# Input layouts, load order and small-tensor packing in a two-layer attention and expert kernel

### What does this kernel compute?

```python
# layer 0: gated long convolution, kv[i,j,h] = k[h,i]*v[h,j], by FFT along the 256 columns
y = irfft(rfft(kv) * rfft(ssm_kernel))[..., :L]
out = einsum('bijhl,bhil->bjhl', y + kv * D, q)          # k = v = ctx, q = layernorm(x)
x = x + out
# layer 0: experts
aff = sigmoid(xn @ wa); topk_p, topk_i = top_k(aff, 2)    # xn = layernorm(x)
expert(e) = (gelu(xn @ g[e] + gb[e]) * (xn @ w1[e] + b1[e])) @ w2[e] + b2[e]
x = x + xn + sum(shared experts) + sum(top-2 routed, weighted)
# layer 1: masked cross attention, q from layernorm(x), k and v from ctx
amap = softmax(mask * (q k / sqrt(8)) - (1 - mask) * 1e6) * mask
x = x + amap v
# layer 1: ternary feed-forward
h = square(relu(xn @ ternary(W_fc).T))
x = x + rmsnorm(h) @ ternary(W_proj).T
```

### What was edited?

The host writes `x`, `ctx`, the Toeplitz chunks and the experts so that each load reads one contiguous block. Seven small tensors (query, key and value weights, gate and up biases, router weights, D, query and key biases, mask columns) come as one table `small` of 474 columns by one load; `mask_all` is read from rows repeated on the host. `x` is loaded from SyncE's queue, second. The first four experts are loaded ahead of the small mask and bias transfers. Two refills of expert weights stand ahead of the mask spills, one ahead of the fills, the others behind them. ScalarE clears the value tile before the spread queries, and rounds the router's weights before the first four experts. GpSimd makes the low parts of the first four experts before the mask steps. TensorE runs 18 pairs of filler matmuls at the start instead of 14, and the value projection in two halves, before and after the first transpose.

```diff
@@ tiles
-    wqkv = sb("wqkv", [P, 3, P])
-    bqk = sb("bqk", [P, 2])
+    small = sb("small", [P, SMALL])
+    wqkv = small[:, 0:3 * P].rearrange("p (n c) -> p n c", n=3)
+    bcol = small[:, AT_BCOL:AT_WA].rearrange("p (n e) -> p n e", n=2)
+    wa = small[:, AT_WA:AT_D].rearrange("p (k e) -> p k e", k=KB)
+    dcol = small[:, AT_D:AT_BQK]
+    bqk = small[:, AT_BQK:AT_MASK]
+    mask_col = small[:, AT_MASK:SMALL].rearrange("p (k b) -> p k b", k=KB)
...
@@ SyncE
             sp.dma_start(ctx_t[:, :, :], a["ctx_t"]).then_inc(ctx_t_in, DMA)
+            sp.dma_start(x_all[:, :, :], a["x"]).then_inc(x_in, DMA)
             def toeplitz_load(c):
-                hs = slice(TH * c, TH * c + TH)
-                sp.dma_start(tmat[:, hs, :], a["toeplitz"][:, hs, :]).then_inc(toep_in[c], DMA)
+                sp.dma_start(tmat[:, TH * c:TH * c + TH, :], a["toeplitz"][c]).then_inc(toep_in[c], DMA)
+            def weights_load(j):
+                if j >= WR:
+                    sp.wait_ge(used, j - WR + 1)
+                sp.dma_start(w_raw[:, j % WR, :], a["experts"][j]).then_inc(w_in[j % WR], DMA)
             toeplitz_load(0)
-            sp.dma_start(ctx[:, :].rearrange("p (b l) -> p b l", b=B), a["ctx"].rearrange("b p l -> p b l")).then_inc(ctx_in, DMA)
+            sp.dma_start(small[:, :], a["small"]).then_inc(small_in, DMA)
+            sp.dma_start(ctx[:, :], a["ctx"]).then_inc(ctx_in, DMA)
             toeplitz_load(1)
             toeplitz_load(2)
             toeplitz_load(3)
+            for j in range(WS):
+                weights_load(j)
             sp.dma_start(mrow[:, :], a["mask"]).then_inc(mrow_in, DMA)
-            for dst, src in ((wqkv[:, :, :], "wqkv_t"), (bqk[:, :], "bqk"), (mask_col[:, :, :], "mask_col")):
-                sp.dma_start(dst, a[src]).then_inc(kv_in, DMA)
-            sp.dma_start(bv[:, :], a["bv"].rearrange("(o c) -> o c", o=1)).then_inc(kv_in, DMA)
-            weights_load(0)
-            weights_load(1)
-            for dst, src in ((wa[:, :, :], "wa"), (bcol[:, :, :], "bcol"), (b2[CT:CT + NE, :], "b2")):
-                sp.dma_start(dst, a[src]).then_inc(small_in, DMA)
-            sp.dma_start(mask_all[:, :], bass.AP(a["mask"].tensor, 0, [[0, P], [1, BL]])).then_inc(mask_in, DMA)
-            for j in range(2, WR):
+            sp.dma_start(bv[:, :], a["bv"].rearrange("(o c) -> o c", o=1)).then_inc(bv_in, DMA)
+            sp.dma_start(b2[CT:CT + NE, :], a["b2"]).then_inc(b2_in, DMA)
+            sp.dma_start(mask_all[:, :], a["mask_rows"]).then_inc(mask_in, DMA)
+            for j in range(WS, WR):
                 weights_load(j)
             sp.wait_ge(convolved, CONV_PAIRS)
...
+            for j in range(WR, WR + 2):
+                weights_load(j)
             sp.wait_ge(aug_step, AUG_STEPS)
...
             sp.dma_start(aug_dram[:, 1, 0], aug[:, 1, 0, :]).then_inc(aug_out, DMA)
+            weights_load(WR + 2)
             sp.wait_ge(kz_clear, 2)
             sp.wait_ge(aug_out, (2 * NSLOT + 1) * DMA)
...
-            for j in range(WR, NE):
+            for j in range(WR + 3, NE):
                 weights_load(j)
@@ GpSimd: the ones of vo and the low parts of experts 0 to 3 move ahead of this
+            for j in range(WS):
+                weights_low(j)
...
+            pool.wait_ge(mrow_in, DMA)
             then(nc.gpsimd.tensor_scalar(mwork[:, 0, :], mrow[:, :], -NEG, None, ALU.mult))
@@ ScalarE
-            act.dma_start(x_all[:, :, :], a["x"].rearrange("b p l -> p b l")).then_inc(x_in, DMA)
-            act.dma_start(dcol[:, :], bass.AP(a["D"].tensor, 0, [[0, P], [1, H]])).then_inc(d_in, DMA)
...
+            clear(vo[:, :, :, :].rearrange("p b k v -> p (b k v)"), vo_clear)
             for m in range(CONV_PAIRS):
                 keep_spread(m)
+            act.wait_ge(small_in, DMA)
+            nc.scalar.copy(wa_high[:, :, :], wa).then_inc(wa_ok, 1)
+            nc.scalar.mul(wqkv[:, 0, :], wqkv[:, 0, :], SCALE).then_inc(wq_scaled, 1)
+            nc.scalar.mul(bqk[:, 0:1], bqk[:, 0:1], SCALE).then_inc(wq_scaled, 1)
             for j in range(WS):
                 weights_high(j)
-            clear(vo[:, :, :, :].rearrange("p b k v -> p (b k v)"), vo_clear)
             clear(qs[MAX_AT:P].rearrange("p a l -> p (a l)").bitcast(F32), cleared)
-            act.wait_ge(small_in, 3 * DMA)
-            nc.scalar.copy(wa_high[:, :, :], wa[:, :, :]).then_inc(wa_ok, 1)
-            act.wait_ge(kv_in, 4 * DMA)
-            nc.scalar.mul(wqkv[:, 0, :], wqkv[:, 0, :], SCALE).then_inc(wq_scaled, 1)
-            nc.scalar.mul(bqk[:, 0:1], bqk[:, 0:1], SCALE).then_inc(wq_scaled, 1)
             act.wait_ge(kv_done, 1)
@@ TensorE
-            keep_warm(14, 0)
+            keep_warm(18, 0)
...
-            attention_values()
+            attention_values(range(2))
             turn(1, 0, x_turned, 6)
+            attention_values(range(2, B * KB))
             turn(1, 1, x_turned, 6)
```

More of the change, by code:

```diff
@@ L84 @@
 AUG_STEPS = 3 + 2 * 5
+AT_BCOL = 3 * P
+AT_WA = AT_BCOL + 2 * NE
+AT_D = AT_WA + KB * E
+AT_BQK = AT_D + H
+AT_MASK = AT_BQK + 2
+SMALL = AT_MASK + KB * B
 ROUTE_STEPS = 5
@@ L172, in build_in @@
     rstd = sb("rstd", [P, 4, B, 1])
-    wqkv = sb("wqkv", [P, 3, P])
-    bqk = sb("bqk", [P, 2])
+    small = sb("small", [P, SMALL])
[5 more added lines that the diff above has]
+    mask_col = small[:, AT_MASK:SMALL].rearrange("p (k b) -> p k b", k=KB)
     bv = sb("bv", [1, P])
     mask_all = sb("mask_all", [P, BL])
-    mask_col = sb("mask_col", [P, KB, B])
-    dcol = sb("dcol", [P, H])
     qkf = sb("qkf", [P, BL])
@@ L205, in build_in @@
     w_low = sb("w_low", [P, WS, WU], F32R)
-    wa = sb("wa", [P, KB, E])
-    bcol = sb("bcol", [P, 2, NE])
     b2 = sb("b2", [P, L])
@@ L265, in build_in @@
     aug_dram = scratch("aug_dram", (B, 2, 1 + NSLOT, L))
-    ctx_in, x_in, pick_in, ctx_t_in, d_in, kv_in, small_in, mrow_in, mask_in = (
-        sem(n) for n in ("ctx_in", "x_in", "pick_in", "ctx_t_in", "d_in", "kv_in", "small_in", "mrow_in", "mask_in"))
+    ctx_in, x_in, pick_in, ctx_t_in, small_in, bv_in, b2_in, mrow_in, mask_in = (
+        sem(n) for n in ("ctx_in", "x_in", "pick_in", "ctx_t_in", "small_in", "bv_in", "b2_in", "mrow_in", "mask_in"))
     toep_in = [sem(f"toep_in{c}") for c in range(H // TH)]
@@ L467, in _ @@
                     conv_outer(nc.gpsimd, 1, k, b, kv2_ok)
[L469 to L485, removed]
             pool.wait_ge(vo_clear, 1)
@@ L502, in _, with then @@
                 weights_low(j)
+            steps = [0]
+            def then(ins):
+                steps[0] += 1
+                ins.then_inc(aug_step, 1)
+                pool.wait_ge(aug_step, steps[0])
+            pool.wait_ge(mrow_in, DMA)
+            then(nc.gpsimd.tensor_scalar(mwork[:, 0, :], mrow[:, :], -NEG, None, ALU.mult))
+            then(nc.gpsimd.tensor_scalar(mwork[:, 1, :], mrow[:, :], -1.0, 1.0, ALU.mult, ALU.add))
+            then(nc.gpsimd.memset(aug[:, 1, 0, :], 1.0))
+            for t in range(2):
+                for n in range(3):
+                    then(nc.gpsimd.tensor_copy(aug[:, t, 1 + n, :], mwork[:, t, :]))
+                    if n < 2:
+                        then(nc.gpsimd.tensor_tensor(mwork[:, t, :], mwork[:, t, :], aug[:, t, 1 + n, :], ALU.subtract))
+            assert steps[0] == AUG_STEPS
             pool.wait_ge(mask_in, DMA)
@@ L778, in _ @@
                 norm_mean(dve, 0, b)
-            dve.wait_ge(d_in, DMA)
+            dve.wait_ge(small_in, DMA)
             dve.wait_ge(head_ok, 1)
-            nc.vector.tensor_tensor(head_d[:, :], head_of[:, :], dcol[:, :], ALU.mult).then_inc(head_ok, 1)
+            nc.vector.tensor_tensor(head_d[:, :], head_of[:, :], dcol, ALU.mult).then_inc(head_ok, 1)
             dve.wait_ge(head_ok, 2)
@@ L812, in _ @@
             dve.wait_ge(wa_ok, 1)
-            nc.vector.tensor_tensor(wa_low[:, :, :], wa[:, :, :], wa_high[:, :, :].bitcast(F32), ALU.subtract).then_inc(wa_ok, 1)
+            nc.vector.tensor_tensor(wa_low[:, :, :], wa, wa_high[:, :, :].bitcast(F32), ALU.subtract).then_inc(wa_ok, 1)
             def conv_add(b):
@@ L1130, in attention_keys, with attention_values @@
             def attention_keys():
-                pe.wait_ge(kv_in, 4 * DMA)
+                pe.wait_ge(small_in, DMA)
                 pe.wait_ge(ctx_in, DMA)
                 nc.tensor.matmul(bank[:, KEY_BANK, :], wqkv[:, 1, :], ctx[:, :], start=True, stop=True).then_inc(kv_done, 1)
-            def attention_values():
+            def attention_values(blocks):
                 pe.wait_ge(const_ok, 3)
-                nc.tensor.matmul(bank[:, VALUE_BANK, :], one_row[:, :], bv[:, :].rearrange("o (n c) -> o n c", n=1).broadcast_to([1, B * KB, P]),
-                                 start=True, stop=True)
-                for n in range(B * KB):
+                pe.wait_ge(bv_in, DMA)
+                if blocks[0] == 0:
```

(21 more changed lines are left out.)

### Where does the old version spend its time?

How to read it: one execution, slowest core, us unless ns; L and a number is a source line. 1 busy time by engine, 2 the same in 40 slices (tenths; PEclk the granted TensorE clock), 3 DMA queues, 4 the chain that set the end, 5 groups by cost and what they waited for, 6 DMA issues and landing times.

```text
span 164.5 us, 3755 instructions; the slowest of 8 cores (160.8 to 164.5 us)
## 1 busy us (share of the span) xinstructions
PE 135.5 (82%) x1026; PEld 97.6 (59%) x1026; DVE 109.4 (66%) x227; ACT 96.3 (59%) x186; POOL 70.8 (43%) x119
## 2 busy tenths in 40 slices
PE   6459999715999999999987449999799998699861
PEld 4356667303999898999865326454343433678651
DVE  3570736362445555899999674888777887865972
ACT  4712457823596299957310405446988799866840
POOL 3009770891027557999801960132324310100730
PEclk9987999975599999999999975999999999999999
DMA  4798795792106546656121000000000000000001
GB/s 96 168 356 272 133 266 214 251 306 108 48 12 195 140 142 154 160 178 193 52 74 56 16 0 0 0 0 4 0 4 2 2 0 4 2 4 0 0 2 64
DMA packets 6777, 15.12 MB, mean 92 GB/s; under 512 B 1398, under 2 KB 3205, under 8 KB 6405
## 3 DMA queue, kind: packets, MB, share of 16 engines
q1 hardware_dynamic: 6341, 14.61, 29.7%
q10 hardware_dynamic: 416, 0.27, 0.7%
HBM read 14.21 MB, written 0.67 MB: 90 GB/s over the span
## 4 chain that ended last, share of the span: by engine, by line
PE 41%; issue 15%; ACT 13%; DVE 13%; SPq 8%; DMA 7%; DVEq 1%; ACTq 0%
PE bank L1179 9%; DMA w_raw<-in_experts 7%; PE bank L1285 6%; PE bank L1217 5%; PE bank L1270 5%; PE bank L1310 4%; PE bank L1332 3%; SPq L387 3%; DVE x_all L870 2%; ACT work L707 2%; DVE xn L337 2%; PE bank L1295 2%; DVE y L1047 1%; DVE front L935 1%; DVE t_sum L926 1%
## 5 line engine op out<-in xcount | busy, mean ns | idle before, releaser
L498 POOL TENSOR_TENSOR w_low<-w_raw,w_high 128x512 fp32r<-128x512 f32 x18 | 23.3, 1308 | 14.8 <-ACT w_high L574 14.6
L986 DVE TENSOR_REDUCE mx<-bank 128x2 f32<-128x512 f32 x32 | 21.1, 687 | 6.9 <-PE bank L1285 6.5
L1179 PE MATMUL bank<-x_high,w_high 128*128 128x256 f32 x72 | 23.5, 327 | 0.3 <-DVE y L860 0.3
L1179 PE MATMUL bank<-x_low,w_high 128*128 128x256 f32 x72 | 20.9, 290 | 0.0
L1179 PE MATMUL bank<-x_high,w_low 128*128 128x256 f32 x72 | 20.8, 289 | 0.0
L1217 PE MATMUL bank<-w_raw,y 128*128 128x256 f32 x72 | 18.5, 381 | 2.0 <-DVE x_all L870 1.8
L707 ACT ACTIVATE work<-bank 128x512 f32<-128x512 f32 x32 | 17.2, 603 | 2.3 <-PE bank L1310 1.8
L1179 PEld LDWEIGHTS bank<-x_high,w_high 128*128 128x128 f32 x72 | 14.4, 200 | 1.8 <-issue 1.4
L1217 PEld LDWEIGHTS bank<-w_raw,y 128*128 128x128 f32 x72 | 12.3, 188 | 3.9 <-issue 2.9
L633 ACT ACTIVATE gl<-bank,bcol 128x256 f32<-128x256 f32 x18 | 8.5, 475 | 10.4 <-PE bank L1179 10.1
L1179 PEld LDWEIGHTS bank<-x_low,w_high 128*128 128x128 f32 x72 | 14.4, 200 | 0.3
(11 more groups left out here) (194 smaller groups left out, 314.0 us busy)
## 6 DMA issues: line engine op xcount, KB each, us to landing
w_raw<-in_experts SPq DMA_DIRECT2D x18, 384.0 KB, 3.6
front<-in_toeplitz SPq DMA_DIRECT2D x4, 512.0 KB, 9.8
front<-in_w_fc SPq DMA_DIRECT2D x1, 1024.0 KB, 7.0
front<-in_w_proj SPq DMA_DIRECT2D x1, 1024.0 KB, 9.9
pick_q<-in_pick_q SPq DMA_DIRECT2D x1, 576.0 KB, 10.9
att_k_dram<-kpart SPq DMA_DIRECT2D x3, 128.0 KB, 3.1
kz<-att_k_dram SPq DMA_DIRECT2D x2, 192.0 KB
x_all<-in_x ACTq DMA_DIRECT2D x1, 256.0 KB, 5.4
```

What stands on the lines that cost most here:

```text
L498: nc.gpsimd.tensor_tensor(w_low[:, s, :], w_raw[:, j % WR, 0:WU], w_high[:, s, :].bitcast(F32), ALU.subtract).then_inc(w_low_ok, 1)
L986: nc.vector.tensor_reduce(mx[:, u, i % KB, :, i // KB], bank[:, g % 3, :].rearrange("p (e s) -> p e s", e=2), AX_X, ALU.max).then_inc(redu ...
L1179: mm = nc.tensor.matmul(o, w[:, j % WS, c], xs[:, k, :], start=(k == 0 and n == 0), stop=(k == KB - 1 and n == 2))
```

### How long did it take before?

| | |
|---|---|
| time, 3 runs | 164.66, 166.52, 167.0 us; median 166.52 |
| the profiled execution | 166.04 us, span of its slowest core 164.5 us |
| spans of the 8 cores | 160.8 to 164.5 us |
| PE busy | 135.5 us (82%) |
| DVE busy | 109.4 us (66%) |
| ACT busy | 96.3 us (59%) |
| POOL busy | 70.8 us (43%) |
| DMA | 15.12 MB in 6777 packets, mean 92 GB/s |
| chain that ended last | PE 41%, issue 15%, ACT 13%, DVE 13%, SPq 8%, DMA 7% |

### What did the forecast say?

TensorE's convolution was taken to set the pace up to about 27 us, then a serial chain to the experts. 2.8 + 0.3 + 0.7 - 2.6 = 1.2 us less gave 165.3 us, range 162.3 to 167.6.

### Faster or slower?

The kernel now needs 2.5% more time.

The changed kernel takes 170.34 us (median of 4 runs, 169.16 to 170.96) against 166.18 us before: a ratio of 1.025, 95% interval 1.016 to 1.035. The profiled execution took 170.96 us, with a span of 169.4 us on its slowest core, core 1, the slowest before too.

What follows compares the result with a forecast made beforehand.

Steps and rivals of the forecast that it cites:

- the term for the late refills: SyncE's queue: fourth refill leaves about 13 us after the first, formerly 7; slack takes half of 6 us; 2.6 us charged.
- the next Gelu: In ScalarE's in-order program, busy 12.99 of 14 us from 58 to 72: it would wait for the fourth refill ahead of Gelus.
- the stretch after the transposes: From 39.5 to 58 us the granted clock averages 0.84; running partly at 1.2 GHz cost about 3 us.
- The gain before the experts: On the path up to the experts: savings of 2.8, 0.3 and 0.7 us.
- ScalarE's order: Clear in early idle time, rounding before the experts: VectorE adds the convolution at about 29.7, not 32.5 us; 2.8 us less.
- The convolution's start: At the kernel's start, earlier data and more fillers may add 0.3 us of gain.
- The value blocks around the transpose: Between 39.5 and 58 us they shorten TensorE's pause but leave it mostly idle around two transposes; 0.7 us gained.
- the strongest way to slower: Clock falls anyway, refills arrive later, ScalarE's backlog holds through the experts: loses 5.5 against 3.1 us, 168.9 us.

### Why was the prediction wrong?

**The outcome and its cause.** The forecast was 1.2 us less, 165.3 us; measured were 4.2 us more, 170.3 us. The main cause is the new order on SyncE's queue: the fourth refill of expert weights (a load into the ring of seven raw buffers) is issued behind 13 small spills and 10 small fills of mask rows. With the spills and fills put back ahead of the refills, and nothing else changed, the kernel took 161.2 us, 3.1% less than the kernel before. With that order alone put into the kernel before, it took 173.2 and 174.4 us, about 7 us more. All other parts of the change together are a gain.

**The step that failed** is the term for the late refills, "I charge 2.6 us", after letting slack take half of a delay of 6 us (half would leave 3.0 us, so the sum is 0.4 us short there too). The order cost 9.1 us, by the run that undoes it (170.3 against 161.2 us); on the slowest core's trace the way from 5.6 us ahead to 4.9 us behind is 10.5 us. The delay of the issue was foreseen, even a little too long: the fourth refill was to leave about 13 us after the first instead of 7, and left 11.3 us after it instead of 7.1, so 4.2 us late. Three things were missing:

- Landing. The sum has the later issue, and nothing for a slower landing behind the small fills. The fourth refill landed 7.9 us after its issue on the slowest core, where in the kernel before it took 3.7. Two fills of three rows each stood ahead of it: with these two moved behind three more refills, the refills landed after 3.3 to 4.9 us in all cores and the kernel took 164.9 us, against 170.3.
- Slack. In the kernel before, this refill landed only 1.0 us before ScalarE came to round it. The issue 4.2 us later and the landing 4.2 us longer, less that 1.0 us, make the 7.4 us that ScalarE waited. ScalarE's instructions come in program order, and what TensorE first misses behind the late rounding is not the next Gelu but the scaled output of an earlier expert, which it needs one expert sooner. Of ScalarE's 7.44 us TensorE felt 7.13.
- The clock. While TensorE stood the granted clock fell from 2.4 to 1.2 GHz, and the next 6.2 us of products ran at 0.51. That added about 3.0 us. The prediction priced the clock only in the stretch after the transposes, not as something that a stall on a refill would cost again.

The Trainium skill, "TensorE: Matmul & The Clock Gate", section "Part 1: The HAM clock gate", says that the gate sets the clock by how busy the array has lately been; the trace agrees, with 0.78 us busy in a stretch of 7.9 us and a clock of 0.51 behind it.

**The gain before the experts was under-sized.** Predicted were 2.8 + 0.3 + 0.7 = 3.8 us; in the slowest core VectorE added the convolution 5.2 us earlier and the experts' second products began 5.6 us earlier. The kernel with the order of the spills put right shows 5.1 us in the time (161.2 us at a ratio of 0.969).

- ScalarE's order: 2.8 us were predicted. VectorE's wait of 3.46 us for the rounded table went, as forecast, but the sums became the next wait. ScalarE's new order alone, in the kernel before, brought VectorE's addition 2.5 us forward in the mean of the cores, but only 1.2 us on the slowest, and was worth 1.0% of the time, 1.6 us. (That kernel's slowest core is core 2; the mean is over all eight.) In the three cores whose clock stayed full through the convolution's start the addition came at 26.6 to 27.4 us, as early as in the changed kernel; in the five others at 28.7 to 31.4.
- The convolution's start: 0.3 us were predicted, and here most of the missing part lies. Its first product came at 8.32 us instead of 9.99 on the slowest core, and between 11 and 14.3 us it no longer ran at a clock of 0.5 to 0.57. In the kernel before, the clock fell below full speed between 8 and 16 us in six cores of eight; in the changed one in none. The four added pairs of filler matmuls are not what did it: with the spills and fills ahead of the refills, 14 pairs instead of 18 took 161.2 us as well, and the clock fell in one core of eight. Which part of the earlier first Toeplitz load is due to the layout, the packed table or the order of the queue was not tried.
- The value blocks around the transpose: 0.7 us were predicted. The convolution was added 5.2 us earlier and the experts' second products began 5.6 us earlier, so everything between them gave at most 0.4 us. The clock stayed low as long as before: after the second transpose it was 0.50 from 34 to 38 us and 0.57 from 38 to 40, in the kernel before 0.50 from 38 to 44 us and 0.68 from 44 to 46. This was read from the traces, not run by itself.

**What held.** The prediction named this loss as the strongest way to slower, "the refills arrive later than that", with 168.9 us; the measured time is 1.4 us beyond that. That this figure comes near is partly luck: it set a loss of 5.5 us against a gain of 3.1, and measured were 9.1 against 5.1. Contiguous blocks for the experts were neither the cure nor the cause. With the experts in their old layout, rows of 3 KB 54 KB apart, the stall in the traced execution was 6.5 us on the same core, and the one execution whose time can be compared took 169.1 us.

### What carries over to other kernels?

In a queue that one engine issues in order, ask of each small transfer what stands behind it, and put transfers whose result is needed 50 us later behind those that a ring of buffers waits for, or finish them before the ring starts to turn. A late transfer costs its wait, what stands behind it in the waiting engine's program, and the low clock with which TensorE returns; slack has to be counted to the first dependent instruction, not to the most familiar one. The slowest of eight cores sets the time here, so the spread of a landing time across cores (3.7 us from issue to rounding on one core, 8.1 us on another) is a term of the sum as much as its median.

### What did the runs show of the hardware that was not expected?

Two small transfers, three rows each, issued directly ahead of three refills of 384 KB, went with landings about 4 us longer on the slowest core: landings of 7.9 to 8.4 us with the small ones ahead, 4.0 to 4.5 us on the same core with them behind. Eight fills of six rows each stood ahead of the refills in both cases. The end of the slow landings shows a DMA share of 0.22 at 84 GB/s where the middle shows 0.83 at 249. The Trainium skill, "DMA: Bandwidth & Descriptors", section "Why a DMA increments its semaphore by 16 and not by 1", states that a transfer issued by SyncE runs on the largest number of engines up to 16 that divides the slowest dimension on both sides, and on the lowest-numbered ones. By that rule a fill of three rows runs on 3 engines, a share of 0.19; the measured 0.22 and the run with the fills moved fit it. That exactly these three engines were behind was not seen engine by engine, and the repeated reading of one row of 512 bytes by the same two fills was not tried apart. Why they did harm on some cores only stays open: in the traced execution the refills landed after 7.4 to 8.4 us on cores 0, 1, 3 and 6, and after 3.6 to 5.3 us on the other four. It is not a matter of the core alone: with the experts in their old layout, and the fills as they were, ScalarE waited 1.7 us for the fourth refill on core 0 and 7.4 us on core 4, in the changed kernel 6.5 and 1.7 us.
